# Integer weights converted in six pieces, and the programs of four engines reordered, in a decoder layer on eight cores

**Trace summary.** One profiled execution on the slowest core, in us unless ns is written; L12 is line 12 of the kernel. 1 busy time (PEld: TensorE's weight loads), 2 busy tenths in 40 slices (PEclk: granted clock), 3 DMA queues, 4 the chain that ended last, 5 costly groups with the idle time before them and its releaser, 6 DMA issues.

```text
span 80.9 us, 2098 instructions; the slowest of 8 cores (79.3 to 80.9 us)
## 1 busy us (share of the span) xinstructions
PE 72.5 (90%) x809; PEld 54.7 (68%) x809; DVE 52.3 (65%) x133; ACT 41.5 (51%) x87; POOL 36.2 (45%) x59
## 2 busy tenths in 40 slices
PE   4999999999999999899999999849999999999500
PEld 1344865436877567678696787627999999999400
DVE  3870561586099557948889989974496633388860
ACT  1400552926954979949635565437816763830000
POOL 5999000000073350398724244220184749888330
PEclk9999999999999999999999999995699999999995
DMA  1989987899996622321200000000000000000113
GB/s 16 273 194 255 253 203 132 273 298 358 323 295 196 134 55 52 64 42 31 43 0 0 0 8 4 0 0 8 0 0 0 0 8 0 0 0 0 65 64 130
DMA packets 7129, 7.63 MB, mean 94 GB/s; under 512 B 3408, under 2 KB 5840, under 8 KB 7120
## 3 DMA queue, kind: packets, MB, share of 16 engines
q1 hardware_dynamic: 6832, 7.12, 31.9%
q10 hardware_dynamic: 288, 0.39, 1.7%
HBM read 5.90 MB, written 0.52 MB: 79 GB/s over the span
## 4 chain that ended last, share of the span: by engine, by line
PE 69%; DVE 11%; ACT 7%; issue 5%; POOL 3%; POOLq 1%; ACTq 0%
PE ps L1075 14%; PE ps L1093 5%; PE ps L989 5%; PE ps L982 4%; PE ps L906 4%; PE ps L935 4%; PE ps L1009 4%; ACT e L355 4%; PE ps L1087 4%; PE ps L912 3%; PE ps L884 3%; PE ps L1046 3%; PE ps L953 3%; DVE x_tok L675 2%; POOL rstd L513 2%
## 5 line engine op out<-in xcount | busy, mean ns | idle before, releaser
L513 POOL TENSOR_TENSOR rstd<-ve,minus_half 128x1 f32<-128x1 f32 x12 | 6.9, 574 | 9.1 <-DVE ve L671 9.1
L206 POOL TENSOR_TENSOR hid_lo<-hid,hid_hi 128x512 fp32r<-128x512 f32 x6 | 7.7, 1292 | 3.1 <-ACT hid_hi L421 3.1
L355 ACT ACTIVATE e<-ps 128x1024 f32<-128x1024 f32 x8 | 8.0, 1026 | 0.5 <-PE ps L935 0.5
L218 POOL CAST wgate<-igate 128x1536 fp32r<-128x1536 int32 x1 | 1.5, 1463 | 14.5 <-DMA igate<-in_w_gate 14.5
L751 DVE SCALAR_TENSOR_TENSOR hid<-ps,silu 128x512 f32<-128x512 f32 x6 | 4.2, 692 | 5.5 <-ACT silu L416 4.2
L606 DVE TENSOR_REDUCE sums<-squares 128x32 f32<-128x512 f32 x4 | 2.7, 686 | 6.7 <-ACT squares L307 6.7
L675 DVE TENSOR_SCALAR x_tok<-x_tok,mv,rstd 128x256 f32<-128x256 f32 x12 | 5.8, 488 | 1.2 <-POOL rstd L513 1.0
L307 ACT ACTIVATE squares<-ps 128x512 f32<-128x512 f32 x4 | 2.4, 596 | 7.4 <-PE ps L884 5.5
L1075 PE MATMUL ps<-x_hi,wgate 128*128 128x256 f32 x24 | 6.1, 289 | 0.0
L1075 PE MATMUL ps<-x_lo,wgate 128*128 128x256 f32 x24 | 5.9, 280 | 0.0
L1075 PE MATMUL ps<-x_hi,wup 128*128 128x256 f32 x24 | 5.9, 279 | 0.0
(11 more groups left out here) (112 smaller groups left out, 195.2 us busy)
## 6 DMA issues: line engine op xcount, KB each, us to landing
igate<-in_w_gate SPq DMA_DIRECT2D x1, 768.0 KB, 10.3
iup<-in_w_up SPq DMA_DIRECT2D x1, 768.0 KB, 12.5
idown<-in_w_down SPq DMA_DIRECT2D x1, 768.0 KB, 14.1
v_spread<-v_rows SPq DMA_DIRECT2D x16, 34.0 KB, 2.0
x_in<-in_x_feat SPq DMA_DIRECT2D x4, 128.0 KB, 5.8
wxkv<-in_w_kv SPq DMA_DIRECT2D x1, 512.0 KB, 7.5
ctx_in<-in_ctx_feat SPq DMA_DIRECT2D x4, 128.0 KB, 6.2
x_tok<-in_x_rows SPq DMA_DIRECT2D x4, 128.0 KB, 7.7
```

What stands on the lines that cost most here:

```text
L206: eng.tensor_tensor(hid_lo[:, k, :, :, :].rearrange("p j t k -> p (j t k)"), hid[:, k % 2, :], f32(hid_hi[:, k, :, :, :].rearrange("p j t ...
L355: act.activation(e[:, t % 2, c, :, :], ps[:, 0:ROWS, c * D:(c + 1) * D], ACT.Exp, scale=SCORE_SCALE / 4)\
L513: pool.tensor_tensor(rstd[n - 1][:, t:t + 1], ve[n - 1][:, t:t + 1], minus_half[:, :], ALU.pow).then_inc(sem(f"rstd{n}"), 1)
```

**Old kernel.**

| | us |
|---|---|
| median of 2 runs (lowest, highest) | 82.66 (82.51, 82.80) |
| the profiled execution | 82.58 |
| its span on the slowest core, core 0 (all cores) | 80.9 (79.3 to 80.9) |
| TensorE matmuls busy | 72.5 (90%) |
| VectorE busy | 52.3 (65%) |
| ScalarE busy | 41.5 (51%) |
| GpSimd busy | 36.2 (45%) |

**Computes.**

```python
x = layernorm(x + self_attention(x))          # per sequence of 128 tokens, 16 heads of 16
x = layernorm(x + block_attention(x, ctx))    # keys and values from ctx, blocks of 8 tokens
x = layernorm(x + ffn(x))

def self_attention(x):
    q, k, v = split(x @ w_qkv.T)
    q, k = rms_norm(q), rms_norm(k)
    y = softmax(q @ k.T * scale) @ v
    Vn = v / max(norm(v), 1e-12)
    y = y - sum(y * Vn, -1) * Vn
    return y @ w_proj.T

def ffn(x):                                   # w_gate, w_up, w_down are int32
    g, u = x @ (w_gate.float() / 127).T, x @ (w_up.float() / 127).T
    return (silu(g) * u) @ (w_down.float() / 127).T
```

**Modification.**

`weights_float` converts half of a weight in one instruction, and is called twice for each; the waits of `gate_up` and `down` on its semaphore count 4 and 6 in place of 2 and 3. In the lists of ScalarE, GpSimd, VectorE and TensorE steps change places. No other step is added, removed or altered. Lists are cut to the moved steps and their neighbours.

```diff
 
-        def weights_float(eng, n):
-            name, raw, w = (("gate", igate, wgate), ("up", iup, wup), ("down", idown, wdown))[n]
+        def weights_float(eng, n, half):
+            name, raw, w, parts = (("gate", igate, wgate, C), ("up", iup, wup, C), ("down", idown, wdown, 2 * UNITS))[n]
+            some = slice(half * parts // 2, (half + 1) * parts // 2)
             eng.wait_ge(sem(f"raw_{name}"), 16)
-            eng.tensor_copy(w[:, :, :], raw[:, :, :]).then_inc(sem("w_float"), 1)
+            eng.tensor_copy(w[:, some, :], raw[:, some, :]).then_inc(sem("w_float"), 1)
 
...
             logs_and_exps()
+            copy_values(0)
             square(0)
             square_values(0)
+            square_values(1)
             log_mean(0)
-            copy_values(0)
+            square_values(2)
             exp_root(0)
-            square_values(1)
-            square_values(2)
+            square(1)
+            copy_odd(0)
+            square_values(3)
             copy_keys(0)
-            square(1)
             copy_values(1)
-            copy_odd(0)
             copy_values(2)
+            copy_values(3)
+            log_mean(1)
             copy_even(0)
-            copy_values(3)
-            square_values(3)
-            log_mean(1)
             exp_root(1)
+            key_feat(0)
             square(2)
-            key_feat(0)
             log_mean(2)
+            copy_odd(1)
+            copy_even(1)
+            exp_root(2)
             exps(0, 0)
-            copy_odd(1)
+            copy_keys(1)
             exps(0, 1)
-            exp_root(2)
-            copy_even(1)
-            copy_keys(1)
             copy_strips(0)
             exps(1, 0)
+            exps(1, 1)
             copy_odd(2)
-            exps(1, 1)
-            copy_even(2)
             square(3)
             copy_keys(2)
+            copy_even(2)
             log_mean(3)
...
             copy_odd(3)
+            copy_keys(3)
             copy_even(3)
-            copy_keys(3)
             copy_strips(2)
...
             y_feat(2)
+            block_exp(0)
             query_feat(1)
-            block_exp(0)
+            copy_p(0)
             y_feat(3)
-            copy_p(0)
             block_exp(1)
...
             gate(0, 0)
-            hidden_high(0, 0)
             gate(0, 1)
...
             x2_high(3)
+            hidden_high(0, 0)
+            gate(0, 2)
             hidden_high(0, 1)
-            gate(0, 2)
             hidden_high(0, 2)
...
                 clear_values(n)
-            weights_float(pool, 0)
             value_unit(pool, 0)
+            value_unit(pool, 1)
+            weights_float(pool, 0, 0)
+            weights_float(pool, 0, 1)
             along(pool, 0)
+            value_unit(pool, 2)
             share(pool, 0)
-            value_unit(pool, 1)
+            weights_float(pool, 1, 0)
+            weights_float(pool, 1, 1)
+            value_unit(pool, 3)
             along(pool, 1)
...
             share(pool, 1)
-            value_unit(pool, 2)
-            weights_float(pool, 1)
             along(pool, 2)
...
             share(pool, 2)
-            value_unit(pool, 3)
             along(pool, 3)
...
             deviation(2, 3)
+            weights_float(pool, 2, 0)
+            weights_float(pool, 2, 1)
             hidden_low(pool, 0, 0)
...
             hidden_low(pool, 0, 2)
-            weights_float(pool, 2)
             hidden_low(pool, 1, 0)
...
             sum_squares(1)
-            sum_values(2)
-            sum_values(3)
             newton(1)
...
             sum_squares(2)
+            sum_values(2)
+            sum_values(3)
+            invert_all()
             value_rows(0)
             newton(2)
-            invert_all()
             normalise(2)
...
             along_unit(0)
+            denominators(0)
             dots(0)
             take_off(0)
-            denominators(0)
             sum_squares(3)
...
             statistics1(0)
+            spread1(0)
             denominators(1)
-            spread1(0)
             take_off(1)
...
             dots(2)
-            denominators(2)
             residual1(1)
...
             spread1(1)
+            denominators(2)
             take_off(2)
...
             block_max(0)
+            below_max(0)
             along_unit(3)
             dots(3)
-            below_max(0)
             denominators(3)
...
             block_max(1)
+            below_max(1)
             norm1(2)
-            below_max(1)
+            block_sums(0)
             residual1(3)
             statistics1(3)
-            block_sums(0)
             spread1(3)
...
             statistics2(0)
+            block_sums(1)
             spread2(0)
-            block_sums(1)
             block_mean(1)
             block_max(2)
+            below_max(2)
             norm2(0)
             statistics2(1)
-            below_max(2)
             spread2(1)
...
                 if k == 0:
-                    pe.wait_ge(sem("w_float"), 2)
+                    pe.wait_ge(sem("w_float"), 4)
                 if k < 2:
...
                 if t == 0 and d == 0:
-                    pe.wait_ge(sem("w_float"), 3)
+                    pe.wait_ge(sem("w_float"), 6)
                 pe.wait_ge(sem("hid_lo"), k + 1)
...
             turn_qk(1)
+            values(0)
             scores(0)
-            values(0)
             values(1)
...
             turn_x1(1)
+            turn_left(2)
             turn_y(3)
-            turn_left(2)
             cross_query(1)
             proj(2)
+            turn_p(0)
             cross_scores(1)
             turn_left(3)
-            turn_p(0)
+            cross_values(0)
             proj(3)
             turn_x1(2)
-            cross_values(0)
             turn_p(1)
...
             cross_query(3)
+            cross_scores(3)
             turn_x2(0)
-            cross_scores(3)
             turn_p(2)
```

**Estimate beforehand.** TensorE was taken to bound the kernel, so only its small waits could be won: -0.3 + 0.2, and up to 0.3 from small waits, about -0.3 us, giving 82.3 us, range 81.2 to 83.4.

**Effect.** The edit cost 1.1% of the run time.

| | before | after |
|---|---|---|
| median (lowest to highest), us | 82.80 (81.95 to 83.76), 21 runs | 83.85 (82.72 to 85.82), 22 runs |
| the profiled execution's span, slowest core, us | 80.9 | 82.1 |
| spans of all cores, us | 79.3 to 80.9 | 80.3 to 82.1 |
| TensorE busy, us | 72.5 | 72.2 |
| GpSimd busy, us | 36.2 | 36.4 |

The change made the kernel slower: the ratio of after to before is 1.0107, 95% interval 1.0075 to 1.0138, so 0.9 us more (0.6 to 1.1). The forecast was a gain, and the time lies above its range.

The account below looks back on a forecast made before the run.

Parts of the forecast that it names:

- The weight pieces fall into GpSimd's idle times: 0: On GpSimd: the weight pieces take the same 1.5 us per weight and fall into its idle times, effect 0.
- below_max(1) fits into the wait, gain up to 0.3: On VectorE: below_max(1) fits into the wait for a power of 0.56 us, gain up to 0.3 us.
- the wait of 1.1 us before the second tile's turn for the feed-forward part would stay: On TensorE: norm2(1) still stands behind block_max(3) and below_max(3) on VectorE, so the 1.1 us wait stays.
- 0.3 us of slack is left: cost 0: At TensorE's first turn: ScalarE copies values first, normalised q and k come about 0.8 us later, 0.3 slack remains, cost 0.
- cost 0.1 to 0.2: On TensorE: half the 3.65 us of value products goes ahead of scores(0), delaying the second exponentials; cost 0.1 to 0.2 us.
- VectorE inverts earlier, gain 0: VectorE inverts value norms near 21 instead of 24.86 us, but TensorE had not waited for that: gain 0.
- The price of the lower clock, 0.7: Half-clock slices at 57 to 61 us can shrink or grow with where idle time falls: 0.7 us either way.
- The slower way that the prediction named: Gaps of 0.5 us at the first turn and first exponentials, then a second half-clock stretch: 83.9 us.

**Why the prediction was wrong.**

The forecast was 82.3 us, a gain of 0.3; the measurement is 83.85, a ratio of 1.0107 (1.0075 to 1.0138). The main cause, shown by undoing the parts: GpSimd's conversions and unit values now run beside small VectorE steps and hold them, and other moves put tile 3 later on the same path, so that TensorE, which was full, came to its first down product 0.85 us later. Here and below, times in a trace are measured from the start of TensorE's second pair of q, k products, as the first weights land at another moment on every core. With the conversions moved away and the even query copies ahead of the key copies again, 0.38 of the 0.85 came back; with the later part of the other three lists as before, 0.26; with both of these and the earlier part as before, all of it, at a ratio of 1.0029 (0.9983 to 1.0076). None of this was in the sum.

- **"The weight pieces fall into GpSimd's idle times: 0" is the step that failed most.** It priced the conversions by GpSimd's own idle time and forgot that GpSimd's work holds VectorE. With GpSimd's new list and pieces alone in the old kernel, the time rose by a ratio of 1.0078 (1.0035 to 1.0122) and the down products began 0.64 us later: a VectorE step on 32 elements a row that takes 0.25 us took 0.56, one of 0.19 took 0.43. In the changed kernel the step of 0.25 took 0.55. The last step of the second layer norm took 0.78 in place of 0.41 beside the conversion of the down weight; with that conversion moved behind it, the time from the first gate product to the first down product fell by 0.12 to 0.19 us. The row was there to be read before: root_sq, the square in the head norms' Newton step, took 1.31 us beside a conversion of 1.46, and 0.19 elsewhere. The Trainium skill, in "SBUF — State Buffer", section "Who interferes with whom", says that a VectorE instruction with two inputs in SBUF contends with a GpSimd instruction that reads SBUF, and that the order of issue decides which of the two is blocked. The trace agrees: the held Newton steps, all with two inputs in SBUF, ended 0.04 to 0.05 us after the GpSimd instruction that had started first, and the product with root_n, which has one input in PSUM, took 0.69 us beside a conversion as elsewhere. The norm step of 0.78 us reads one tile only, and ended 0.15 us after the first of the two conversions.
- **"below_max(1) fits into the wait, gain up to 0.3" brought no gain; its surroundings lost.** The block softmax of tile 0 was put ahead of the projection of tile 3 on TensorE, ScalarE and VectorE. That projection, proj(3), began 0.44 us later than with the old later lists, and the turn of tile 3 behind its first layer norm 0.28 us later, with a wait of 0.15. With these later parts put back, 0.26 to 0.29 us came back there and at all later steps. The prediction looked at the one step that won and not at the tile that ends last in this stage. That the wait of 1.1 us before the second tile's turn for the feed-forward part would stay was right.
- **The even copy was not named at all.** For tiles 2 and 3 the key copy now goes ahead of the even query copy, and the scores wait for the last of the three copies. With the conversions moved away alone, tile 3's value products gained 0.03 us; with the two even copies back in front as well, 0.26. Each of the two causes hid the other, so no single undoing shows the size of either. The prediction took every item alone and added; on an engine that waits for the latest of several inputs, items of one wait make a maximum.
- **"0.3 us of slack is left: cost 0" at the first turn** had the delay right and the slack too large. The writing of the normalised q and k moved from 4.03 us (11.42 - 7.39) to 4.85 (12.83 - 7.98), so by 0.82, near the 0.8 said. After the change the turn followed its end (4.85 + 0.69 = 5.54) by 0.15, at 5.69; before, it came at 5.60, so the slack was 5.60 - 4.03 - 0.69 - 0.15 = 0.73, and 0.09 was lost there and 0.12 by the second tile's turn. For the value products ahead of scores(0), "cost 0.1 to 0.2", at most 0.05 is left. These two make 0.17 us by the second tile's value products; 0.19 was left in tile 3 when the conversions and the even copies were put back.
- **"VectorE inverts earlier, gain 0" was right: nothing shows a gain from it.** The price of the lower clock, 0.7, was low: a core with the short stretch at about half clock began the gate products 1.1 us later than its neighbours, in kernels old and new. In the profiled executions it was on one core before and on two after. The mean clocks of the other executions show that the change did not bring more of it: 0.96 to 0.97, as on those cores, stands for 20 of 128 cores in 16 executions of before and for 25 of 184 in 23 of after (those in which every core's mean was above 0.9), and the other cores' spans have medians of 80.3 and 81.0 us.

The slower way that the prediction named would have given 83.9 us, next to the 83.85 measured, but that is luck: it wanted gaps of 0.5 us at the first turn and at the first exponentials and a second half-clock stretch, where 0.09 us was lost at the first turn, 0.17 by the second tile's value products, and no core of after had a second stretch. The range, 81.2 to 83.4, was too narrow on the slow side: it allowed errors on waits that were in the rows and none on waits that a new order could make.

**What to carry to other kernels.**

When work is moved on GpSimd, look at what VectorE does at the same time, not only at whether GpSimd is idle: place long GpSimd instructions beside VectorE steps that read PSUM or that nobody waits for, and look for small steps of a page that take several times their usual time. When one engine is full, every move on another is priced by the latest input of the full engine's next wait; two causes behind the same wait hide each other, and must be undone together. A longer wait in a list is a loss only if no step of the same engine has moved out from in front of it: here one grew from 0.3 to 0.8 us and cost nothing, as a product of 0.44 us that stood in it now stands behind. To compare orders across cores, measure from an event behind the first load: differences of 0.1 us then show, though the spans of the cores scatter by 1 us and more.

**What the runs showed of the hardware.**

VectorE steps with two inputs in SBUF, however small, were held to the end of GpSimd's instruction in old and new kernels alike. In the eight kernels' profiles, on all cores, 165 Newton steps (root_sq, root_u, root_n) started while a GpSimd instruction was running, and each ended 0.04 to 0.05 us after it; one more that started within 0.01 us of it was not held. The hold was largest on core 5 of before, 1.27 us (1.46 in place of 0.19), where the step started 0.05 us after a conversion of 1.46:

```profile
23.25 1.46 DVE L612 TENSOR_TENSOR root_sq<-root 128x32 f32<-128x32 f32 x1
```

The length of the GpSimd instruction caps it: beside pieces of 0.83 us each the longest step on core 1 of after was this one:

```profile
23.64 0.73 DVE L621 SCALAR_TENSOR_TENSOR root_n<-root_u,root 128x32 f32<-128x32 f32 x1
```

So halving the instruction shortened the longest hold, but the new list holds more steps: on core 1 of after four Newton steps took 0.29, 0.55, 0.73 and 0.55 us, where on core 0 of before one took 1.31.

A wait for the first weights can cost twice. With the earlier lists put back, core 0 waited 2.07 us for them; the windows of that core are (us, busy time and instructions of TensorE, its weight loads, VectorE, ScalarE and GpSimd, then granted clock, DMA share, GB/s):

```profile
6.00:8.00 2.00, 0.00 (x0) 0.00 (x0) 0.00 (x0) 0.00 (x0) 2.00 (x2) 1.00 1.00 252
8.00:10.00 2.00, 1.97 (x4) 1.30 (x5) 0.00 (x0) 0.00 (x0) 0.19 (x1) 0.59 1.00 301
10.00:12.00 2.00, 2.00 (x6) 1.22 (x5) 0.65 (x2) 0.98 (x2) 0.00 (x0) 0.56 0.92 256
```

TensorE stood idle from 6 to 8 us at full clock, and then ran near 1.2 GHz, the lower of its two levels, for most of 4 us: 1.5 us lost beside the wait. A core of the same execution that waited 1.4 us kept its full clock. But the length of the wait alone does not decide it: with GpSimd's part alone in the old kernel, core 0 waited 0.45 and then 1.91 us and had a granted clock of 1.00 from 6 to 12 us. The moment when the first weights land, this low clock and the later short stretch make most of the scatter between cores here, as the distances between TensorE's events otherwise repeat within 0.03 us on most cores of a kernel.
